# Mark rows padded to 128 partitions, and layer four of a graph network rebuilt on them

## The diff under test

The mark rows and the table that they meet get 128 partitions instead of 8; the added rows of the table are zero, those of the marks one. This touches every loop that uses marks, in layers one, two and four. Layer four drops its index rows, its squares, its compares and the second gather:

- score loop: one-hots by Relu from marks; a matmul of 204 columns gathers the 64 features and the source term together (three bf16 parts each), 12 more columns add the destination term; attribute sums are bf16 matmuls of 12 columns with a bf16 one-hot; the collected rows go to DRAM (`stash_h`); the bend (a maximum with 0.2 times itself) is made once over all scores at the end
- maxima: layer two's pass with four heads instead of the old one
- sum loop: the rows come back from DRAM; one-hots by Relu from marks; the weighted sums stay float32

```diff
-        g.axis = st.sb("axis", [KM, 2, 2, LO], BF16)
+        g.axis = st.sb("axis", [P, 2, 2, LO], BF16)
+                pool.memset(g.axis[:, :, :, :], 0.0).then_inc(axis_clear, 1)
-                sp.dma_start(g.axis[:, :, :, :], g.axis_dram).then_inc(out, 16)
+                sp.dma_start(g.axis[0:KM, :, :, :], g.axis_dram).then_inc(out, 16)
 class Marks:
-        self.rows = [st.sb(f"marks{h}", [KM, SPAN], BF16) for h in range(2)]
+        self.rows = [st.sb(f"marks{h}", [P, SPAN], BF16) for h in range(2)]
...
+D3 = D + HEADS
+A3 = 3 * HEADS
+def gat_score(nc, g, l_parts, d_parts, recs, attr_parts, attr_sum, scores):
...
+                def columns(half, m, k):
+                    for t in range(GRP):
+                        mm = pe.matmul(ps_o[k % 2][:, t * LO:(t + 1) * LO], marks.tile(h, q, t), g.axis[:, 0, 1, :],
+                                       start=True, stop=True)
...
+                def gather(i, n, k, chunk, cd):
+                    pe.wait_ge(hots.ready, n * 2 + 2)
+                    pe.wait_ge(used, n + 1)
+                    for t in range(GRP):
+                        pe.matmul(out, hots.hot[0][k % HOT][:, e],
+                                  l_parts[:, bass.ds(chunk[(k % GH) * GRP + t], 1), :].rearrange("p a f -> p (a f)"),
+                                  start=True, stop=False)
+                        pe.matmul(out.rearrange("p (s f) -> p s f", s=3)[:, :, D:D3], hots.hot[1][k % HOT][:, e],
+                                  d_parts[:, bass.ds(cd, 1), :].rearrange("p a (s h) -> p (a s) h", s=3),
+                                  start=False, stop=True)
+                    pe.wait_ge(hot_col, n + 3)
+                    for t in range(GRP):
+                        mm = pe.matmul(ps_x[k % 2][0:LO, SUMS:SUMS + A3], oh[k % 4][:, t, :],
+                                       attr_parts[:, bass.ds(n * GRP + t, 1), :].rearrange("p a f -> p (a f)"),
+                                       start=(t == 0), stop=(t == GRP - 1))
...
+            def _(act):
+                        act.activation(oh[k % 4][:, :, :].rearrange("p t l -> p (t l)"), ps_o[k % 2][:, 0:GRP * LO],
+                                       ACT.Relu).then_inc(hot_col, 1)
+                        hots.compare(act, n, k, gathered)
...
+            def _(v):
+                    v.tensor_reduce(z[k][:, :, :],
+                                    ps_x[k % 2][:, :].rearrange("p (t x) -> p t x", t=GRP)[:, :, 0:W]
+                                    .rearrange("p t (s f) -> p t f s", s=3), AX_X, ALU.add).then_inc(used, 1)
+                    v.tensor_tensor(scores[:, bass.ds(n * GRP, GRP), :], z[k][:, :, D:D3],
+                                    recs[:, bass.ds(n * GRP, GRP), 2:REC], ALU.add).then_inc(scored, 1)
+                    v.tensor_tensor(cell, cell, ps_x[k % 2][0:LO, SUMS:SUMS + A3], ALU.add).then_inc(attr_added, 1)
...
+def gat_sum(nc, g, scores, top_parts, total):
...
+                def ahead(half, m, k):
+                    pe.matmul(ps_r[:, :], g.axis[:, 0, 1, :], marks.group(h, q), start=True, stop=True).then_inc(spread, 1)
+                    for t in range(GRP):
+                        mm = pe.matmul(ps_o[k % 2][:, t * LO:(t + 1) * LO], marks.tile(h, q, t), g.axis[:, 0, 1, :],
+                                       start=True, stop=True)
+                def tops(m, k, cd):
+                    for t in range(GRP):
+                        mm = pe.matmul(ps_b[k % 2][:, t * A3:(t + 1) * A3], hot[k % 4][:, t * P:(t + 1) * P],
+                                       top_parts[:, bass.ds(cd, 1), :].rearrange("p a f -> p (a f)"),
+                                       start=True, stop=True)
+                def collect(n, k):
+                    for t in range(GRP):
+                        mm = pe.matmul(ps_y[k % 2][:, 0:M], oh[k % 4][:, t, :], y[k % 2][:, t, :],
+                                       start=(t == 0), stop=(t == GRP - 1))
...
 def layer_gat(nc, g, W):
-            load_slots(nc, g, "load3", slots, attr[:, GRP:, :])
-            turn_slots(nc, g, "turn3", slots, g.row_src, g.row_dst)
-            score_pass(nc, g, "gat_score", ..., slots, attr, attr_sum)
-            empty_scores(nc, "gat_empty", H, slots, scores)
+                        v.wait_ge(recs_in, 16)
+                        split3(v, done, recs[:, :, 2:REC], attr_parts[:, :, :].rearrange("p n (s h) -> p n s h", s=3),
+                               rest_a[:, :, :])
+            gat_score(nc, g, l_parts, d_parts, recs, attr_parts, attr_sum, scores)
-            rows = s2.sb("rows", [NI, U, H, 2, P], BF16)
-            turn_scores(nc, g, "gat_turn", H, scores, rows)
-            max_pass(nc, g, "gat_max", H, rows, top)
+            rows = s2.sb("rows", [P, H, 2 * HALF * P], BF16)
+            turn_stacked(nc, g, "gat_turn", H, scores, rows)
+            raise_maxima(nc, g, "gat_max", H, rows, top)
-        sum_pass(nc, g, "gat_sum", H, scores, top_parts, h_parts, slots, total)
+        gat_sum(nc, g, scores, top_parts, total)
```

More of the change, by code:

```diff
@@ L566, in chunks_of @@
     return values
[L569 to L585, removed]
 WARM = 18
@@ L642, in _ @@
                     v.sem_inc(split, 1)
+            @block.gpsimd
+            def _(pool):
+                pool.memset(g.axis[:, :, :, :], 0.0).then_inc(axis_clear, 1)
             @block.sync
@@ L1059, in _ @@
                 v.wait_ge(added, 1)
[L1062 to L1105, removed]
 AHEAD = 2
@@ L1303, in _ @@
             def _(pool):
-                pool.memset(part[:, :, :, :, IT:P // 2], 0.0).then_inc(split, 1)
+                pool.memset(part[:, :, :, :, IT:P // 2], 0.0).then_inc(emptied, 1)
             @block.vector
@@ L1591, in _ @@
                 sp.wait_ge(out, 32)
[L1594 to L1626, removed]
@@ new lines @@
+D3 = D + HEADS
+def gat_score(nc, g, l_parts, d_parts, recs, attr_parts, attr_sum, scores):
+    H = HEADS
+    W = 3 * D3
+    ROOM = 256
+    with Stage(nc, "gat_score") as st:
+        where = st.sb("where", [1, NT], I32)
+        dsts = st.sb("dsts", [1, NG], I32)
+        marks = Marks(g, st)
+        hots = Hots(g, st, marks)
+        oh = [st.sb(f"oh{k}", [P, GRP, LO], BF16) for k in range(4)]
+        z = [st.sb(f"z{k}", [P, GRP, D3], F32) for k in range(KT)]
+        ps_x = [st.ps(f"ps_x{k}", [P, GRP * ROOM], F32) for k in range(2)]
+        ps_o = [st.ps(f"ps_o{k}", [P, 512], F32) for k in range(2)]
+        where_in, gathered, used = st.sem("where_in"), st.sem("gathered"), st.sem("used")
+        apart_col, hot_col = st.sem("apart_col"), st.sem("hot_col")
+        attr_added, scored = st.sem("attr_added"), st.sem("scored")
+        stashed = [st.sem(f"stashed{k}") for k in range(KT)]
+        SUMS = 2 * ROOM - 2 * A3
@@ L1651, in _, with step @@
                 sp.dma_start(where[:, :], g.src_dram).then_inc(where_in, 16)
-                sp.dma_start(dsts[:, KG:], g.dst_dram).then_inc(where_in, 16)
+                sp.dma_start(dsts[:, :], g.dst_dram).then_inc(where_in, 16)
+                sp.wait_ge(marks.ones_set, 2)
+                for h in range(2):
+                    marks.load(sp, h, h)
+                def step(i, last):
+                    for k in range(KT):
+                        sp.wait_ge(used, i * KT + k + 3)
+                        sp.dma_start(g.stash_h[bass.ds(i * KT + k, 1), :, :].rearrange("a p f -> p (a f)"),
+                                     z[k][:, :, :].rearrange("p t f -> p (t f)")).then_inc(stashed[k], 16)
+                        if k % GH == 1 and not last:
+                            sp.wait_ge(hots.apart, (i * 2 + k // GH + 1) * 2 * GH)
+                            marks.load(sp, i * 2 + k // GH + 2, k // GH)
@@ L1654, in _ @@
+                with sp.Fori(0, IT - 1) as i:
+                    step(i, False)
+                step(IT - 1, True)
+                for k in range(KT):
+                    sp.wait_ge(stashed[k], 16 * (IT + 1))
+            @block.gpsimd
+            def _(pool):
+                marks.ones(pool)
             @block.tensor
             def _(pe):
-                pe.sem_inc(gathered, 2)
+                pe.sem_inc(gathered, HOT)
+                pe.sem_inc(hot_col, 2)
                 pe.wait_ge(where_in, 32)
-                if attr is not None:
-                    pe.sem_inc(attr_mm, 1)
@@ L1691, in _, with step @@
-                if attr is not None:
-                    sum_attr(NG, (NG - 1) % 2, NT)
-            if attr is not None:
-                @block.gpsimd
-                def _(pool):
-                    with pool.Fori(0, NI) as i:
-                        for k in range(KG):
-                            pool.wait_ge(attr_mm, i * KG + k + 1)
-                            pool.tensor_copy(cols[k % 2][:, :], slots[:, 1, bass.ds(i * U + k * GRP, GRP)]
-                                             ).then_inc(staged, 1)
+                def step(i, last):
+                    for k in range(KT):
+                        n = i * KT + k
```

(119 more changed lines are left out.)

467 lines of the change are left out of this document (159 added, 308 removed).

## The computation

```python
# layer four: H = 4 heads, C = 64 features, 16 attributes per edge
a_src_n = einsum('nhc,hc->nh', xw, att_src)
a_dst_n = einsum('nhc,hc->nh', xw, att_dst)
cnt = segment_sum(ones_like(dst), dst)
loop_attr = segment_sum(edge_attr, dst) / maximum(cnt, 1.0)[:, None]
a_edge = einsum('ehc,hc->eh', (ea @ W_edge).reshape(-1, H, C), att_edge)
alpha = a_src_n[src2] + a_dst_n[dst2] + a_edge
alpha = where(alpha >= 0, alpha, 0.2 * alpha)
amax = segment_max(alpha, dst2)
ae = exp(alpha - amax[dst2])
attn = ae / segment_sum(ae, dst2)[dst2]
agg = segment_sum(xw[src2] * attn[:, :, None], dst2)
```

## Where the time went without the edit

| | us |
|---|---|
| time, median of 3 (lowest, highest) | 9385.84 (9382.46, 9389.43) |
| the profiled execution's own time | 9387.89 |
| its span | 9386.1 |
| TensorE matmul busy | 7540.5 (80%) |
| TensorE weight load busy | 5202.2 (55%) |
| VectorE busy | 5511.0 (59%) |
| ScalarE busy | 3411.6 (36%) |
| GpSimd busy | 1445.1 (15%) |

### One profiled run, no edit

How to read it: one execution, slowest core, us unless ns; L and a number is a source line. 1 busy time by engine, 2 the same in 40 slices (tenths; PEclk the granted TensorE clock), 3 DMA queues, 4 the chain that set the end, 5 groups by cost and what they waited for, 6 DMA issues and landing times. The chain is left out here.

```text
span 9386.1 us, 187631 instructions
## 1 busy us (share of the span) xinstructions
PE 7540.5 (80%) x46504; PEld 5202.2 (55%) x46505; DVE 5511.0 (59%) x17878; ACT 3411.6 (36%) x7766; POOL 1445.1 (15%) x1976
## 2 busy tenths in 40 slices
PE   1554542777668999999995997999899999999996
PEld 0433331444544444324774995888766665666664
DVE  6555554555325555563114445666699998777775
ACT  2100000444404555203770002343322224788884
POOL 0777774000002222100000000000000000000000
PEclk9999999555665555557997995555599999999997
DMA  1000001000201111001333000000000000000000
GB/s 62 3 3 3 3 3 36 3 3 3 84 2 46 53 54 53 24 5 48 92 89 84 2 2 21 0 0 0 0 0 0 0 0 0 0 0 0 0 0 4
DMA packets 147280, 183.71 MB, mean 20 GB/s; under 512 B 40165, under 2 KB 140893, under 8 KB 145403
## 3 DMA queue, kind: packets, MB, share of 16 engines
q1 hardware_dynamic: 119638, 173.93, 6.2%
q0 software_dynamic: 27520, 8.06, 1.3%
HBM read 100.36 MB, written 80.60 MB: 19 GB/s over the span
## 5 line engine op out<-in xcount | busy, mean ns | idle before, releaser
L501 POOL DMA_INDIRECT slots<-place_stage,place_stage_i x825 | 983.8, 1192 | 359.9 <-issue 357.3
L1830 DVE TENSOR_REDUCE gat_max_group_top<-gat_max_ps_m 125x1 f32<-125x512 f32 x1504 | 960.9, 688 | 1.6 <-PE gat_max_ps_m L1788 1.6
L1788 PE MATMUL gat_max_ps_m<-gat_rows_rows,g_ident_b 94*125 94x512 bf16 x3008 | 897.1, 379 | 0.0
L1893 PE MATMUL gat_sum_ps_y<-gat_sum_y,gat_sum_oh 128*125 128x260 f32 x3016 | 786.5, 405 | 76.9 <-DVE gat_sum_y L1957 64.0
L1665 PEld LDWEIGHTS gat_score_ps_a<-gat_attr_attr,gat_score_oh 128*125 128x125 f32 x3016 | 723.8, 331 | 138.0 <-issue 103.0
L1957 DVE TENSOR_TENSOR gat_sum_y<-gat_sum_ps_x,gat_sum_y 128x256 f32<-128x256 f32 x1504 | 566.2, 418 | 210.1 <-ACT gat_sum_y L1934 209.6
L1260 DVE TENSOR_REDUCE gat_score_z<-gat_score_ps_x 128x264 f32<-128x792 f32 x376 | 369.6, 983 | 489.7 <-PE gat_score_ps_x L1217 489.7
L1893 PEld LDWEIGHTS gat_sum_ps_y<-gat_sum_y,gat_sum_oh 128*125 128x125 f32 x3016 | 550.1, 192 | 192.6 <-DVE gat_sum_y L1957 106.3
L1621 ACT ACTIVATE gat_score_wide<-gat_score_ps_row 125x512 bf16<-125x512 f32 x758 | 411.3, 594 | 630.9 <-PE gat_score_ps_row L1611 630.3
L1665 PE MATMUL gat_score_ps_a<-gat_attr_attr,gat_score_oh 128*125 x3016 | 633.0, 333 | 0.0
L779 DVE TENSOR_TENSOR first_counts<-first_counts,build_blk 125x125 f32 x1504 | 430.8, 286 | 340.3 <-PE build_blk L747 136.4
(11 more groups left out here) (430 smaller groups left out, 14500.1 us busy)
## 6 DMA issues: line engine op xcount, KB each, us to landing
stash<-gat_score_z SPq DMA_DIRECT2D x376, 132.0 KB, 1.7
gat_sum_z<-stash SPq DMA_DIRECT2D x376, 132.0 KB, 2.1
countsd<-first_counts SPq DMA_DIRECT2D x1, 17089.8 KB
second_counts<-countsd SPq DMA_DIRECT2D x1, 17089.8 KB
slots<-place_stage,place_stage_i POOLq DMA_INDIRECT x825, 2.6
load_recs<-slots SPq DMA_DIRECT2D x2, 4512.0 KB, 14.8
sort_attrs<-in_edge_attr_dram SPq DMA_DIRECT2D x1, 6445.3 KB
slots<-decode_empty POOLq DMA_DIRECT2D x1, 4512.0 KB, 71.7
```

The source lines that it names most:

```text
L501: pool.indirect_dma_start(out=rows, out_offset=bass.IndirectOffsetOnAxis(stage_i[:, half, t:t + 1], 0), in_=stage[:, half, t, :], in_offse ...
L1788: mm = pe.matmul(bank[:, :].rearrange("p (u e) -> p u e", u=GRP), one, rows[:, k * GRP:(k + 1) * GRP, h, part, :], start=False, stop=(part ...
L1830: v.tensor_reduce(group_top[b][:, h:h + 1], ps_m[(k * H + h) % 4][:, :], AX_X, ALU.max).then_inc(reduced, 1)
L1893: mm = pe.matmul(ps_y[b][:, 0:M], oh[b][:, t, 0:LO], y[b][:, t, :], start=(t == 0), stop=(t == GRP - 1))
```

## On the chip

Faster: a run takes 10.1% less time than it did.

| | before | after |
|---|---|---|
| time, median (lowest, highest), us | 9384.78 (9382.46, 9389.43) | 8440.18 (8439.95, 8443.28) |
| ratio, 95% interval | | 0.8994, 0.8978 to 0.9009 |
| the profiled execution's own time, us | 9387.89 | 8440.3 |
| its span, us | 9386.1 | 8438.5 |
| TensorE matmul busy, us | 7540.5 | 6186.3 |

A forecast was written before the change was run, and what follows sets the result against it. The prediction took TensorE to bind most of the loops, with its clock as the question. The savings by stage summed to minus 1,290 us, giving 8,090 us, between 7,850 and 8,500.

The forecast's parts named there:

- the counts of layer one: Layer one's block counts, held mostly by VectorE, were to lose 30 us from the padded marks.
- the preparation of layer four: Ahead of layer four's loops: turning slots and emptying scores go, splitting attributes comes, minus 40 us.
- The clock: Layer two's maxima pass at 0.50 (1.2 GHz) lacks active rows; padding the marks to 128 rows should mend it.
- The weight loads: Layer two's maxima: 0.61 us a matmul against 0.43 needed, the rest being loads left open where 8 rows follow 128.
- Maxima of layer four: No row compares, matmul pairs instead of triples; 961 us of reductions bind, about 960 us, minus 105.
- The fear that layer two's maxima would fall back to 1.2 GHz part of the time: Layer two's maxima pass, then waiting for its reductions, might partly lose the full clock; minus 110 us was taken.
- Sums of layer four: No gather, squares or compares; TensorE's 2.65 us a group make 1,000 us instead of 1,376, minus 375.
- Scores of layer four: Layer four's score loop loses one-hots and float sums of attributes; 740 us taken, minus 300.
- ScalarE its limit, 1.8 us a group: In layer four's score loop, three evictions of 512 columns at 594 ns each were to set the pace.
- a mean of full and half clock: Layer four's score loop: 680 us at full clock, 900 at half clock, 740 taken.
- Scores of layer two: From padding alone, layer two's score loop takes 1.75 us a group, 660 us instead of 992, minus 330.
- The forecast's way to the other side: TensorE stays at 1.2 GHz in loops with marks: maxima 1,285 us, sums some 1,900, kernel near 9,900; slower given 0.03.

## Review

### Why the prediction was right, and where it was not

The kernel went from 9,385 to 8,440 us, inside the forecast range of 7,850 to 8,500, but 350 us above the point of 8,090. The main cause of the gain is that mark rows of 128 instead of 8 let TensorE run at 2.4 GHz most of the time and load weights ahead, first in layer two (348 us with the padding alone) and then under layer four's rebuild, which is worth 599 us on top. The four corners show it: neither 9,387 us, padding alone 9,039, rebuild alone 9,833, both 8,440. On rows of 8 the rebuild makes the kernel 446 us slower, because its maxima pass takes 1,842 us in place of 1,065; its sums gain on either (1,376 us before, 1,008 with rows of 8, 994 with 128).

By stage the forecast and the measured changes are: layer two's scores -330 and -264 us, its maxima -110 and -83, the counts of layer one -30 and -1, layer four's scores -300 and -75, its maxima -105 and -137, its sums -375 and -382, and the preparation of layer four -40 and nothing (798 and 800 us from the end of layer two's sums to layer four's scores). Layer four's scores are most of the miss.

The clock, right in direction. The forecast took the low clock of layer two (0.50, that is 1.2 GHz, in a maxima pass in which TensorE was busy for all of 459 us) as want of rows in its 8-row matmuls. With the padding alone that pass went to 0.89 and 383 us, and the score loop from 0.50 to 0.94 and from 992 to 732 us. With the added rows zero in marks and table alike, the clocks stayed (within 0.01) and the loops took as long, so the rows that the instruction names count. With 64 rows the kernel took 9,046 us, layer four's maxima at 1.00, its scores and most of layer two's maxima at 0.50. The Trainium skill ("TensorE: Matmul & The Clock Gate", section "What's actually happening") has the lower clock as the default state, released by recent activity of the array. These traces agree on the two levels, 0.50 and 1.00, and add that an array busy with few rows did not keep it: with 8 rows beside 128 the clock fell from 0.90 to 0.50 while TensorE was busy for 4.00 of 4.00 us.

The weight loads, right and worth less. The forecast read the time above 512 columns' worth (0.61 us a matmul instead of 0.43) as weight loads left open where 8 rows follow 128. In the rebuilt maxima pass of layer four a matmul of 512 columns took 0.61 us with 8 rows at 0.50, 0.36 with 64 rows at 1.00, and with 128 rows VectorE became the limit, 0.31 us a matmul (928/3,008). The pass took 1,842, 1,074 and 928 us. The step from 1,074 to 928, both at 1.00, is what the open weight loads cost. The Trainium skill (same page, "Step-by-step: what each phase is for") says that TensorE pulls a weight load ahead of running matmuls when the row groups don't conflict or it goes to the background buffer. In the trace weight loads of 128 rows behind 128 are pulled ahead, by 0.21 us, and so are those of 94 behind 125 in the kernel before; those of 128 behind 64 or behind 8 are not.

Maxima of layer four, right. Forecast 960 us, bound by the reductions; measured 928, with VectorE busy for 927. The fear that layer two's maxima would fall back to 1.2 GHz part of the time came true in part: their clock is 0.90, and they took 376 us where 349 were forecast.

Sums of layer four, right in size by luck and wrong in cause. Forecast 1,000 us, measured 994 instead of 1,376. The forecast added up TensorE (2.65 us a group) and took it as the limit. Issuing 500 columns a group twice, 79 us of TensorE's time, left the kernel at 8,443 us: TensorE had room for it and the pace comes from elsewhere, by the trace from VectorE waiting for ScalarE's exponential (232 us, in 373 of 376 groups), which was not tested.

Scores of layer four, wrong by most of the miss. The step that failed is "ScalarE its limit, 1.8 us a group", which made 740 us (680 at full clock) of a loop that took 962. It counted engine time only. TensorE's queue also reads 20 chunk numbers into registers once in four groups, and once the engines had become quick nothing covered that: TensorE stood still 92 times for up to 2.1 us, with ScalarE behind it. With the numbers read once ahead of the loop (so that every group gathers from the same chunks) it took 720 us in place of 954 (first to last collected group) and the kernel 8,210, so the reads cost 230 us, two thirds of the distance to the point forecast. Even then ScalarE was busy for only 576 of 735 us and TensorE for 666, so that ScalarE would be the limit is not shown, and 720 beside the forecast 740 is partly luck. In the kernel before the reads were there too, but TensorE was busy for 1,028 of 1,037 us at 1.2 GHz; that its queued matmuls covered the reads is argued from this, not tested. The other half of that step, a mean of full and half clock, had the clock right (0.76) and its effect wrong: extra matmuls brought it to 0.97 and the loop took 967 us, and with the same extra matmuls the reads alone, taken out, still gave 228 us.

Scores of layer two, right in direction and too large: 660 us forecast, 728 measured. The trace shows the same stops there (TensorE idle for 190 us ahead of the gather, in 94 stops), which fits; no run took them away. The counts of layer one were to give 30 us and gave none: the clock stayed at 0.51 with 128 rows as well, with TensorE busy for 572 of 804 us. So 128 rows alone do not raise the clock of a loop. Why this one stays low is open: layer two's scores and maxima, no busier (531 of 728 and 260 of 376 us), were granted 0.94 and 0.90. The traces show only that the clock of the counts fell while TensorE was busy for 11.4 of 50 us near their start, and that it did not come back.

The forecast's way to the other side, TensorE at 1.2 GHz in every loop with marks and the kernel near 9,900 us, is close to what rows of 8 gave (9,833), but by other stages: the maxima took 1,842 us and not 1,285, since the weight loads stay open as well, and the sums stayed at 0.99 and 1,008 us and not 1,900.

### What to carry to other kernels

A matmul with a short contraction can be dearer than a full one: where TensorE is dense but its clock reads 0.50, or a weight load starts together with its own matmul, pad the contraction towards the rows of its neighbours with a zero operand on one side, and test the padding alone as well as the rewrite that stands on it. When a faster clock or fewer instructions shorten a loop, count what the queue itself does between matmuls (register reads from SBUF above all): it is in no busy time, and shows as a stop that returns with the period of the reads. In this kernel it showed only once TensorE had become quicker.

### What the runs showed of the hardware that was not expected

Three matmul streams got three results by their rows: in layer four's maxima pass 8 rows beside 128 ran at 0.50, 64 beside 128 at 1.00 but with 0.14 us a matmul lost (0.357 less 0.213) to weight loads that were not pulled ahead, 128 beside 128 at 1.00 without that loss. Unequal rows as such are no harm: 94 beside 125 ran at 1.00 and 0.22 us a matmul (1,064/4,889). And rows are not all that decides: 64 beside 128 in layer two, in the same run, began at 1.00, fell where TensorE was busy for 3.31 of 4 us, and stayed at 0.50 with TensorE busy for all of the time. A raised clock did not shorten a loop stopped by its queue: from 0.76 to 0.97, by extra matmuls, the loop went from 954 to 967 us, while taking away 20 register reads in four groups gave 230 us, 2.4 us for each of the 94 rounds, and raised the clock to 0.96 as a by-product.
